# One transpose for two attention slices, with V and the transposed probabilities on both partition halves

### What does this kernel compute?

```python
qkv = (xw @ qkv_w + qkv_b).reshape(-1, 49, 3, 6, 32).transpose(2, 0, 3, 1, 4)
q, k, v = qkv[0], qkv[1], qkv[2]
attn = softmax(einsum('bhqd,bhkd->bhqk', q, k) * 32 ** -0.5, axis=-1)
o = einsum('bhqk,bhkd->bhqd', attn, v)            # then proj, residual, LayerNorm, MLP, residual
```

### Which lines change?

One 128x128 transpose takes `prob[:, q, r]` with both hh, padded to 64 keys each, so that hh = 0 arrives on partitions 0 to 48 and hh = 1 on 64 to 112. Pair q uses bank 2 + q % 2, and one copy of 128 partitions fills `pT`. V lies on the same two partition halves, copied in eight pieces; the value products alternate between the halves. The transposes no longer wait for the copy of the pair before.

```diff
@@ -79,12 +79,12 @@
         xhat = sb("xhat", [PT, 2, NPAIR, 256])
         xnT = sb("xnT", [128, 2, UW, WP])
         qkT = sb("qkT", [HC, 4, UT])
-        v_sb = sb("v_sb", [WT, UW, C])
-        prob = sb("prob", [128, NPAIR, 3, 2, WT])
+        v_sb = sb("v_sb", [128, UW, HC])
+        prob = sb("prob", [128, NPAIR, 3, 2, WP])
         mx = sb("mx", [128, NPAIR, 3, 2])
         sm = sb("sm", [128, NPAIR, 3, 2])
         rs = sb("rs", [128, NPAIR, 3, 2])
-        pT = sb("pT", [WT, 2, 2, 3, 128])
+        pT = sb("pT", [128, 2, 3, 128])
         oT = sb("oT", [HC, 2, UT])
         x2 = sb("x2", [PT, NPAIR, C])
         h2T = sb("h2T", [128, 2, UT])
@@ -95,6 +95,7 @@
 
 
         scores = lambda q: ps[:, 3 * (q % 2):3 * (q % 2) + 3, 0:2 * WT].rearrange("p r (a k) -> p r a k", a=2)
+        probs = lambda q: prob[:, q, :, :, 0:WT]
         score_rows = lambda q, w, r, hh: ps[WP * w:WP * w + WT, 3 * (q % 2) + r, WT * hh:WT * hh + WT]
         QKB, VB = 0, 4
         LN1W, LN1B, LN2W, LN2B, B2 = 0, 2, 4, 6, 8
@@ -201,6 +202,7 @@
         def _(dve):
             nc.vector.memset(ps[:, 0:6, :], 0.0)
             nc.vector.memset(xnT[:], 0.0)
+            nc.vector.memset(prob[:], 0.0)
             nc.vector.memset(eps_sb[:], LN_EPS).then_inc(ready, 1)
 
             def norm(which, u, src):
@@ -232,17 +234,17 @@
                 dve.wait_ge(s_full, n + 1)
                 nc.vector.tensor_reduce(mx[:, q], scores(q), AX_X, ALU.max).then_inc(max_done, 1)
                 dve.wait_ge(max_done, n + 1)
-                nc.vector.tensor_tensor(prob[:, q], scores(q), mx[:, q].unsqueeze(3).to_broadcast([128, 3, 2, WT]),
+                nc.vector.tensor_tensor(probs(q), scores(q), mx[:, q].unsqueeze(3).to_broadcast([128, 3, 2, WT]),
                                         ALU.subtract).then_inc(sub_done, 1)
 
             def back(u, q):
                 n = NPAIR * u + q
                 dve.wait_ge(exp_done, n + 1)
-                nc.vector.tensor_reduce(sm[:, q], prob[:, q], AX_X, ALU.add).then_inc(sum_done, 1)
+                nc.vector.tensor_reduce(sm[:, q], probs(q), AX_X, ALU.add).then_inc(sum_done, 1)
                 dve.wait_ge(sum_done, n + 1)
                 nc.vector.reciprocal(rs[:, q], sm[:, q]).then_inc(rec_done, 1)
                 dve.wait_ge(rec_done, n + 1)
-                nc.vector.tensor_tensor(prob[:, q], prob[:, q], rs[:, q].unsqueeze(3).to_broadcast([128, 3, 2, WT]),
+                nc.vector.tensor_tensor(probs(q), probs(q), rs[:, q].unsqueeze(3).to_broadcast([128, 3, 2, WT]),
                                         ALU.mult).then_inc(prob_done, 1)
 
             norm1(0, 0, 0)
@@ -259,8 +261,9 @@
                     dve.wait_ge(av_full, u)
                 for f in range(2):
                     for w in range(2):
-                        ins = nc.vector.tensor_copy(v_sb[:, 2 * f + w:UW:4, :],
-                                                    ps[WP * w:WP * w + WT, 2 + f, 0:2 * C].rearrange("p (e c) -> p e c", e=2))
+                        for hh in range(2):
+                            src = ps[WP * w:WP * w + WT, 2 + f, 0:2 * C].rearrange("p (e h c) -> p e h c", e=2, h=2)
+                            ins = nc.vector.tensor_copy(v_sb[WP * hh:WP * hh + WT, 2 * f + w:UW:4, :], src[:, :, hh])
                 ins.then_inc(v_evac, 1)
                 if not first:
                     dve.wait_ge(pt_full, NPAIR * u)
@@ -272,8 +275,7 @@
                 for q in range(NPAIR):
                     n = NPAIR * u + q
                     dve.wait_ge(pt_full, n + 1)
-                    nc.vector.tensor_copy(pT[:, q % 2, 0], ps[0:WT, 2, 0:384].rearrange("p (r k) -> p r k", r=3))
-                    nc.vector.tensor_copy(pT[:, q % 2, 1], ps[0:WT, 3, 0:384].rearrange("p (r k) -> p r k", r=3)
+                    nc.vector.tensor_copy(pT[:, q % 2], ps[:, 2 + q % 2, 0:384].rearrange("p (r k) -> p r k", r=3)
                                           ).then_inc(pt_evac, 1)
                 if not first:
                     dve.wait_ge(m2_full, 2 * u)
@@ -365,7 +367,7 @@
                     gelus(u - 1)
                 for q in range(NPAIR):
                     act.wait_ge(sub_done, NPAIR * u + q + 1)
-                    nc.scalar.activation(prob[:, q], prob[:, q], ACT.Exp, scale=SCALE).then_inc(exp_done, 1)
+                    nc.scalar.activation(probs(q), probs(q), ACT.Exp, scale=SCALE).then_inc(exp_done, 1)
                 if not first:
                     result(u - 1, half - (1 - par), 1 - par)
                 act.wait_ge(av_full, u + 1)
@@ -502,27 +504,25 @@
                 for q in range(NPAIR + 1):
                     if q < NPAIR:
                         n = NPAIR * u + q
-                        if q >= 1:
-                            pe.wait_ge(pt_evac, n)
-                        else:
+                        if q == 0:
                             pe.wait_ge(sub_done, NPAIR * u + NPAIR)
                         hold(pe, prob_done, n + 1, fence)
-                        for hh in range(2):
-                            for r in range(3):
-                                mm = pe.transpose(ps[0:WT, 2 + hh, 128 * r:128 * r + 128], prob[:, q, r, hh, :],
-                                                  id_sb[:, :])
+                        for r in range(3):
+                            mm = pe.transpose(ps[:, 2 + q % 2, 128 * r:128 * r + 128], prob[:, q, r].rearrange("p h k -> p (h k)"),
+                                              id_sb[:, :])
                         mm.then_inc(pt_full, 1)
                         if q < 3 and not first:
                             mlp_out(u - 1, 1, q)
                     if q >= 1:
                         hold(pe, pt_evac, NPAIR * u + q, fence)
-                        for hh in range(2):
-                            for w in range(2):
-                                for r in range(3):
+                        for w in range(2):
+                            for r in range(3):
+                                for hh in range(2):
                                     tok = PT * (q - 1) + WT * w
+                                    keys = slice(WP * hh, WP * hh + WT)
                                     mm = pe.matmul(ps[32 * r:32 * r + 32, hh, tok:tok + WT],
-                                                   v_sb[:, 2 * (q - 1) + w, HC * hh + 32 * r:HC * hh + 32 * r + 32],
-                                                   pT[:, (q - 1) % 2, hh, r, WP * w:WP * w + WT], start=True, stop=True)
+                                                   v_sb[keys, 2 * (q - 1) + w, 32 * r:32 * r + 32],
+                                                   pT[keys, (q - 1) % 2, r, WP * w:WP * w + WT], start=True, stop=True)
                 mm.then_inc(av_full, 1)
                 if not is_last:
                     norm1_transposes(u + 1)
```

### Where does the old version spend its time?

How to read it: one execution, slowest core, us unless ns; L and a number is a source line. 1 busy time by engine, 2 the same in 40 slices (tenths; PEclk the granted TensorE clock), 3 DMA queues, 4 the chain that set the end, 5 groups by cost and what they waited for, 6 DMA issues and landing times. The chain is left out here.

```text
span 22312.3 us, 287094 instructions
## 1 busy us (share of the span) xinstructions
PE 16801.2 (75%) x84632; PEld 5876.1 (26%) x84632; DVE 19495.2 (87%) x21108; ACT 9584.4 (43%) x14631; POOL 16107.3 (72%) x5892
## 2 busy tenths in 40 slices
PE   8999999989997777777777777777777777777731
PEld 5555555552221111111111111111111111111111
DVE  5555555559998999999999999999999999999976
ACT  3433433337774444444444444444444444444410
POOL 0000000006667999999999999999999999999977
PEclk9999999999997777777777777777777777766765
DMA  0000000016666666666666666666666666666666
GB/s 20 15 16 16 15 16 15 16 37 226 231 227 154 131 129 126 126 128 128 129 129 131 128 128 126 126 129 130 129 128 128 128 127 125 130 131 129 128 144 163
DMA packets 1129422, 2519.98 MB, mean 113 GB/s; under 512 B 247606, under 2 KB 448824, under 8 KB 1112960
## 3 DMA queue, kind: packets, MB, share of 16 engines
q1 hardware_dynamic: 1128320, 2508.11, 50.2%
HBM read 2000.43 MB, written 507.38 MB: 112 GB/s over the span
## 5 line engine op out<-in xcount | busy, mean ns | idle before, releaser
L1212 POOL TENSOR_TENSOR c_pr<-c_hs,c_c_u 128x1568 f32<-128x1568 f32 x3072 | 10794.1, 3525 | 546.5 <-DVE c_hs L1176 473.0
L1119 ACT ACTIVATE c_psum<-c_dt_u,c_a_neg 128x784 f32<-128x784 f32 x6144 | 5641.7, 918 | 8236.2 <-DVE c_hs L1176 8192.6
L1064 PE MATMUL c_psum<-c_pr,c_red 128*64 128x392 f32 x24576 | 7302.9, 713 | 2.7 <-POOL c_pr L1212 2.7
L1176 DVE TENSOR_TENSOR_SCAN c_hs<-c_psum,c_carry,c_dbx 128x784 f32<-128x784 f32 x3264 | 6347.1, 2025 | 0.0
L1053 PE MATMUL c_psum<-c_br_u,c_sel 48*128 48x512 bf16 (+1 forms) x8704 | 3008.3, 438 | 4148.5 <-DVE c_dbx L1156 4051.7
L1156 DVE TENSOR_TENSOR c_dbx<-c_u_u,c_psum 128x784 f32<-128x784 f32 x4352 | 4857.3, 1116 | 51.7 <-PE c_psum L1053 51.7
L195 POOL TENSOR_TENSOR a_xpb<-a_x_sb,a_pb_sb 98x768 f32<-98x768 f32 x128 | 231.5, 1809 | 4641.0 <-DVE a_x L283 4627.4
L1201 POOL TENSOR_TENSOR c_dbp<-c_u_u,c_bp_u 128x784 f32<-128x784 f32 x1792 | 3334.4, 1861 | 42.3 <-DMA c_c_u<-scr_bc 42.3
L1176 DVE TENSOR_TENSOR_SCAN c_hs<-c_psum,c_carry,c_dbp 128x784 f32<-128x784 f32 x1344 | 2734.2, 2034 | 0.0
L1053 PEld LDWEIGHTS c_psum<-c_br_u,c_sel 48*128 48x128 bf16 x8704 | 524.4, 101 | 8379.4 <-DVE c_dbx L1156 7925.3
L1064 PEld LDWEIGHTS c_psum<-c_pr,c_red 128*64 128x64 f32 x24576 | 1804.3, 178 | 3472.2 <-issue 3188.6
(11 more groups left out here) (117 smaller groups left out, 18555.2 us busy)
## 6 DMA issues: line engine op xcount, KB each, us to landing
c_c_u<-scr_bc SPq DMA_DIRECT2D x512, 1568.0 KB, 28.9
c_dt_u<-scr_dt SPq DMA_DIRECT2D x512, 588.0 KB, 7.4
c_u_u<-scr_u SPq DMA_DIRECT2D x512, 588.0 KB, 11.4
c_bp_u<-scr_bc SPq DMA_DIRECT2D x512, 588.0 KB, 22.2
scr_dt<-p_dt_o SPq DMA_DIRECT2D x384, 392.0 KB, 3.0
scr_u<-p_u_o SPq DMA_DIRECT2D x384, 392.0 KB, 2.4
scr_y<-c_y_sb SPq DMA_DIRECT2D x256, 294.0 KB, 17.8
d_yin<-scr_y SPq DMA_DIRECT2D x32, 2352.0 KB, 14.4
```

The source lines that it names most:

```text
L1064: mm = pe.matmul(Y(3 * w + q)[64 * h:64 * h + 64, :], red[:], pr[:, s % RP, HT * h:HT * h + HT], start=(p == 0 and opens(w)), stop=(p == N ...
L1119: nc.scalar.activation(dA(s), dt_u[:, d, s // NPR, :], ACT.Exp, scale=a_neg[:, k, s:s + 1]).then_inc(exp_done, 1)
L1176: nc.vector.tensor_tensor_scan(hs[:, s % RH, way], dA(s)[:, way], data, init, ALU.mult, ALU.add).then_inc(scan_done, 1)
L1212: nc.gpsimd.tensor_tensor(pr[:, s % RP:s % RP + 2, :], hs[:, s % RH:s % RH + 2, :], c_u[:, d, s % NPR:s % NPR + 2, :], ALU.mult).then_inc( ...
```

### How fast was the old version?

| | |
|---|---|
| time, median of 3 runs | 22312.98 us (22303.36 to 22334.86) |
| profiled execution: time, span | 22314.07 us, 22312.3 us |
| span from 1300 to 2500 us (layer 0), busy | TensorE 1090 us, VectorE 660 us, ScalarE 478 us, GpSimd 58 us |
| weight loads of the value products (L523), 1200 to 2400 us | 2976, mean 106 ns |
| matmuls of the value products (L523), 1200 to 2400 us | 2976, mean 206 ns |

### What was expected?

TensorE, working in order and waiting for VectorE's copies, was taken to bound layer 0. 22313 less 420 for the shorter chain and 25 for the clock gave 21868 us, range 21740 to 22000.

### Faster or slower?

Change in run time: -2.6%.

| | before | after |
|---|---|---|
| time, median | 22308.17 us (22295.09 to 22334.86, 4 runs) | 21732.91 us (21730.65 to 21733.43, 4 runs) |
| ratio | | 0.9743, 95% interval 0.9729 to 0.9758 |
| span of the profiled execution | 22312.3 us | 21728.9 us |
| start of the last unit's `xpb` addition on GpSimd | 4871.24 us | 4290.64 us |

A forecast was written before the change was run, and what follows sets the result against it.

The forecast's parts named there:

- TensorE's list and its waits set the pace: In layer 0 TensorE works in list order; both repeated gaps per unit wait for VectorE's copies of transposed probabilities.
- The chain's length: Layer 0 unit, first transposes to last value products: 10.0 becomes 6.7 us, 420 us over 128 units.
- Layer 1 untouched and the longer V copies free: Layer 1 unchanged; V copies add perhaps 0.75 us per unit, hidden in VectorE's idle over 5 us.
- The clock: Behind this stretch it falls to 1.2 GHz a little less often: 25 us, movable by over 100 either way.
- The rival that made it slower: Alternating products stop overlapping weight loads, 0.106 us each instead of 0.02: 8 us a unit, about 22900 us; chance 0.03.

### Why was the prediction right about the waits and missed the size?

**The main cause.** The change took 575 us from the kernel; in the profiled executions layer 0 is 581 us shorter. About 448 us of it is a shorter chain on TensorE: an undisturbed unit went from 37.20 to 33.64 us, 126 times. By the starts in one unit, 1.6 us of that was idle time that waited for VectorE's copies, 1.2 us is the transposes and 0.7 us the value products. About 127 us is the clock of TensorE, which before fell to 1.2 GHz in 55 of 126 units and now falls in none. Putting V and the transposed probabilities back on one partition half, with two copies per pair instead of one and the merged transposes and alternating banks kept, cost 398 us and brought 88 falls. The 1.2 us of the transposes are read from the trace alone: no run put the 24 narrow transposes back into the changed kernel.

**TensorE's list and its waits set the pace: right.** The prediction said that two gaps in each unit, 1.33 and 0.72 us, waited for VectorE's copies, that the first would vanish with alternating banks and the last would shrink to about 0.3 us. The first is gone and the last is 0.42 us. With the wait alone put back into the changed kernel, a gap of 1.21 us came back and the time rose by 157 us. With the alternating banks alone put into the old kernel its unit shrank by 1.43 us.

**The chain's length: near, and partly by luck.** The prediction said that the stretch from the first transposes to the last value products would take 6.7 us instead of 10.0; it takes 6.41. The transposes take 1.85 us, not 4 x 0.42 = 1.68, and the last gap is 0.12 us longer than forecast. The value products were kept at 4 x 0.5 us and take 1.35: that they would get shorter was not in the sum. A group of 24 product instructions takes 0.32 to 0.39 us when V and the transposed probabilities lie on both partition halves, and 0.50 to 0.58 when they are put back onto one half, in the same order. The errors offset each other in part, and what is left is 0.3 us a unit, near 35 us.

**Layer 1 untouched and the longer V copies free: right.** From the start of the last unit's addition on GpSimd to the end of the span it is 17441 us before and 17438 after. The V copies take 2.93 instead of 2.25 us, and VectorE idles 4.85 us behind them, where over 5 was forecast.

**The clock: the step that failed.** The prediction said of the clock that "with shorter gaps it should fall a little less often; I take 25 us for it". It was 127 us, and these 102 us are most of the 135 us between the forecast 21868 and the measured 21732.91 us, which lies 7 us below the range; the shorter products are most of the rest. No row stood behind the 25 us. The prediction gave the clock alone over 100 us either way, and its lower bound, 128 us below the forecast, left little room for anything else to go well. The falls could have been priced from the trace of before: 71 of 126 units take 37.2 us there, most others 38.9 or 39.8, and the mean of 38.2 us less 37.2 is what the clock has to give, 127 us in all.

The reason given does not hold either: shorter gaps are not enough. With V and the probabilities back on one half a unit has 1.27 us of idle time in this stretch instead of the 2.05 us of the old kernel, and half its transposes, and yet the clock fell in 88 units instead of 55. So halving the transposes was not enough to end the falls.

**Why the clock holds now.** Filling the last idle gap of the old kernel with one extra matmul of 196 columns, and nothing else, ended the falls in all 126 units and took the kernel to 22184 us. Its 1.32 us gap further ahead stayed idle. The changed kernel with its own early gap of 1.21 us put back has no fall either. Taking the early gap out of the old kernel left 35 of its 55 falls. The three kernels in which the clock falls often have the long end in common, that is 0.72 us or more of idle time among groups of products of 0.47 to 0.58 us (24 instructions, from start to next start, less idle time):

| kernel | early gap, us | last gap, us | product group, us | units with a fall |
|---|---|---|---|---|
| before | 1.33 | 0.72 | 0.47 to 0.55 | 55 |
| before, alternating banks | none | 0.72 | 0.47 to 0.55 | 35 |
| before, last gap filled | 1.32 | 0.19 | 0.47 to 0.55 | 0 |
| before, both gaps filled | filled | 0.19 | 0.47 to 0.55 | 0 |
| changed | none | 0.42 | 0.32 to 0.39 | 0 |
| changed, wait put back | 1.21 | 0.42 | 0.32 to 0.39 | 0 |
| changed, old order of products | none | 0.40 | 0.34 to 0.41 | 4 |
| changed, one half | 0.47, ahead of the first products | 0.80 | 0.50 to 0.58 | 88 |

The Trainium skill ("TensorE: Matmul & The Clock Gate", What's actually happening) has the clock throttled by default and released by activity, with two levels. The traces agree on the two levels, as 0.50 and 1.00 are what they settle at, and on activity, as more work in a thin stretch, work that nobody needs, kept the upper one; the default state no run here shows. Whether the change's shorter idle time or its shorter products do more for the clock was not tried apart, so what it is about the two halves that holds the clock stays open. The four falls with the old order, whose end differs by some hundredths of a microsecond, suggest that the changed kernel stands near the edge.

**The rival that made it slower** had alternating products stop overlapping their weight loads, for 8 us more a unit. The opposite happened: a weight load still takes 106 ns, the products start closer together, and their order hardly matters (0.1 us a unit with the old order).

### What carries over to other kernels?

Where a kernel repeats one unit, list the distances of its starts before pricing a change. Where a few distinct values come up and the long ones go with a lower granted clock, what they have above the shortest adds up to what the clock can give back; here 127 us, and a change can also make it worse, as the 194 us with one half show. A thin stretch that waits for another engine costs its idle time and, when the clock falls behind it, half the speed of the dense work that follows (5.39 us instead of 2.84 for the projection here); filling one short gap with idle work is a cheap test of that. Price what a new layout does to the instructions that read it, and not only to those that write it.

### What was not expected of the hardware?

- Work in one short gap settled the clock. The old kernel's TensorE was busy 1090 of 1200 us and its last gap was 0.72 us, yet its clock fell in 55 of 126 units; one extra matmul of 196 columns in that gap ended it, although the idle gap of 1.3 us some microseconds earlier stayed.
- Products of 49 rows and 32 columns run faster on two partition halves, 24 instructions in 0.32 us instead of 0.50. The Trainium skill ("TensorEngine Tiling (Array Packing)", Key Properties) says that different tiles of the array can load weights and multiply in parallel, and here the products write three column groups as before but read two row halves instead of one; the trace agrees in direction. That the order hardly matters (0.34 us with all products of one half first) does not follow from neighbours in the list lying on different halves, and stays unexplained.
- Three transposes with 128 columns of weights took 0.42 to 0.48 us where six with 49 took 0.75 to 0.79: one of them costs a fifth more and does the work of two.
